# The second keys' sigmoid by way of the hyperbolic tangent, with a new order of turns, in a two-block transformer kernel

## What was changed

ScalarE takes the hyperbolic tangent of half the argument in place of the exponential of its negative; VectorE then does one operation, (t + 1) times 0.5, in place of an addition and a reciprocal, so the step `K2T_1` and its semaphore wait are gone. The orders of turns of all five engines are new, with new places at the period's start; the number of turns of each unit on each engine is as before.

```diff
-DVE_STEPS = ["ln0_stats", "ln0_agg", "ln0_eps", "X", "Qm", "bd1", "K2T_1", "K2T",
+DVE_STEPS = ["ln0_stats", "ln0_agg", "ln0_eps", "X", "Qm", "bd1", "K2T",
...
 PERIOD = {
-    "sp": "BBDDDCDAAAACCCBBBBDDDDADAAACACCBCBDBBCACA",
+    "sp": "ABDDDDAAAACCCCBBBBDDDAAADDCCACCBBBBAADCCB",
...
-    "dve": "DCCDCCCAACDAAACDAACBACBDACDDCACBBCBBBDBCACAADCBBBDBCCDBCADCACDDAACDCABACACABCDDDDCDBABAADDAB"
...
+    "dve": "CDDABAADAACBAADBDBABBBDACADCCDCCBCCDDCCAADBCBDABCCDBCADDCADCDDBAADCCBACBAACACBDCDBDDBDAAAABD"
...
 BEGIN = {
-    "pe": {"A": (1, 1), "B": (47, 0), "C": (0, 1), "D": (5, 1)},
-    "dve": {"A": (2, 1), "B": (58, 0), "C": (60, 0), "D": (8, 1)},
+    "pe": {"A": (1, 1), "B": (48, 0), "C": (0, 1), "D": (4, 1)},
+    "dve": {"A": (2, 1), "B": (58, 0), "C": (0, 1), "D": (4, 1)},
...
-                    A(K2T[u], S[:, D:2 * D].rearrange("p (t n) -> p t n", t=LT), ACT.Exp,
-                      scale=-0.02 / D ** 0.5).then_inc(*I(u, "K2T"))
+                    A(K2T[u], S[:, D:2 * D].rearrange("p (t n) -> p t n", t=LT), ACT.Tanh,
+                      scale=0.01 / D ** 0.5).then_inc(*I(u, "K2T"))
...
-            def sigmoid_of_exp(u, t, step):
-                v.tensor_scalar(t, t, 1.0, None, ALU.add).then_inc(*I(u, step + "_1"))
-                dve.wait_ge(dve_done[u], at(dve_done, u, step + "_1"))
-                v.reciprocal(t, t).then_inc(*I(u, step))
...
-                    sigmoid_of_exp(u, K2Tf[u], "K2T")
+                    v.tensor_scalar(K2Tf[u], K2Tf[u], 1.0, 0.5, ALU.add, ALU.mult).then_inc(*I(u, "K2T"))
```

More of the change, by code:

```diff
@@ L78 @@
 PERIOD = {
-    "sp": "BBDDDCDAAAACCCBBBBDDDDADAAACACCBCBDBBCACA",
[L80 to L86, removed]
-    "dve": "DCCDCCCAACDAAACDAACBACBDACDDCACBBCBBBDBCACAADCBBBDBCCDBCADCACDDAACDCABACACABCDDDDCDBABAADDAB"
-          "ADDCBBCCBCDCBAABCCDDABBACBCDBBABCDCCAADDBBACBBBADDBBADABBCCCDBDBBDDDACABDDCADDCBBBDAAAAACCDD"
-          "BCBCACABDAACDCACADADCBBBABCBADCCDABABDBBCDDDDCDABACBBDDCDDABADAAABCDACBB",
+    "sp": "ABDDDDAAAACCCCBBBBDDDAAADDCCACCBBBBAADCCB",
+    "pool": "CADDCCBCCABBACDDBAADCCCCBDADDDDACADCAAACADCBCBABBCBDBBBBADDBBCADACADDCABCABCABBDCBDABCADADDB"
+          "CDAADBAACB",
+    "act": "ABAABDACCCDACCBCADACDCBBBDCBCBACBDDBDAABCACDBCBDDDDDADAACDAAABCACBCCBCDACDBDBCABBDBABDDCABCD"
+          "CABDDDCADADBCCBADDBCAACABACBADBCCCADABDCCBBABBBABABDCDCACBDDADDA",
+    "pe": "BABABABDACBCACDCADAACDBDCDDBCBAADBCCDACCDCADCBACADCDDBAABCACDBBDCBDBBADDBDDABDBACDCAADABACBB"
+          "CCDAACDDCABDDBCDCBADCAABDBDCAABBCCCACDBBDACBDCAADDCBDDCBDABBADCBACBDBCABBDACACADDCAACDBADBCC"
+          "BDACBBABBAABBCADBACCCDBCDACD",
+    "dve": "CDDABAADAACBAADBDBABBBDACADCCDCCBCCDDCCAADBCBDABCCDBCADDCADCDDBAADCCBACBAACACBDCDBDDBDAAAABD"
+          "DABBCDDBCDBCDCDBBAACBAABDBCBACDCACADDBBBCABBDCCADBABADCBCBCBCADDADBCBDDACDBDCBDBDBDAADAADACC"
+          "CCCBAABCDCBAADCCDDACAABBBBBACDCABBDCABADBDDCBBBDDCACDBABAABAABCACADDCCCC",
 }
 BEGIN = {
[5 rows of a table removed]
[5 rows of a table added]
 }
```

## The computation

```
Q = (X @ q1_w.T).reshape(b, l, H, d);  K = (X @ k1_w.T).reshape(b, l, H, d)
...
Wc = jnp.cumsum(W * R / Gc, axis=1) * Gc
O1 = jnp.einsum('blhd,blhde->blhe', Q, Wc)
E = V[:, 1:] - O1[:, :-1]
...
K2 = X[:, :-1] @ k2_w.T
K2 = jax.nn.sigmoid(K2 / math.sqrt(dim) * 0.02).reshape(b, l - 1, H, d)
W2 = jnp.cumsum(K2[..., :, None] * E[..., None, :], axis=1)
O2 = jnp.einsum('blhd,blhde->blhe', Qm, W2)
```

## The kernel as it stood

| what | value |
|---|---|
| time, median of 3 runs | 1938.15 us (1937.24 to 1939.44) |
| the profiled execution's own time | 1937.04 us |
| its span | 1935.3 us |
| TensorE matmuls | 1849.8 us busy, 96% |
| TensorE weight loads (overlapped) | 1405.8 us, 73% |
| VectorE | 1569.2 us, 81% |
| ScalarE | 1068.5 us, 55% |
| GpSimd | 715.2 us, 37% |
| the chain that ended last | TensorE 60%, VectorE 25%, issue 9%, GpSimd 4%, ScalarE 2% |

### Its profile

How to read it: one execution, slowest core, us unless ns; L and a number is a source line. 1 busy time by engine, 2 the same in 40 slices (tenths; PEclk the granted TensorE clock), 3 DMA queues, 4 the chain that set the end, 5 groups by cost and what they waited for, 6 DMA issues and landing times.

```text
span 1935.3 us, 40692 instructions
## 1 busy us (share of the span) xinstructions
PE 1849.8 (96%) x14976; PEld 1405.8 (73%) x14976; DVE 1569.2 (81%) x4819; ACT 1068.5 (55%) x2572; POOL 715.2 (37%) x1073
## 2 busy tenths in 40 slices
PE   6999999999999999999999999999999999999998
PEld 4568865878758787587875878658786687866877
DVE  7977899668996789967899678996789867899675
ACT  3356655565465654656545565455654556546563
POOL 3633255322552225422254222542226422264221
PEclk8999999999999999999999999999999999999999
DMA  7010100101000010010100101001010010100101
GB/s 232 2 38 24 56 20 2 38 25 57 18 12 31 21 57 18 12 38 17 55 18 13 37 28 50 12 14 37 28 54 7 14 36 28 54 7 14 36 27 36
DMA packets 60341, 64.02 MB, mean 33 GB/s; under 512 B 17116, under 2 KB 42224, under 8 KB 60144
## 3 DMA queue, kind: packets, MB, share of 16 engines
q1 hardware_dynamic: 55536, 57.24, 8.9%
q10 hardware_dynamic: 4608, 4.20, 0.6%
HBM read 19.43 MB, written 4.19 MB: 12 GB/s over the span
## 4 chain that ended last, share of the span: by engine, by line
PE 60%; DVE 25%; issue 9%; POOL 4%; ACT 2%; DMA 0%; SPq 0%; POOLq 0%; DVEq 0%; ACTq 0%
PE psum L938 11%; PE psum L849 7%; PE psum L950 6%; PE psum L907 5%; PE psum L916 5%; PE psum L890 5%; PE psum L839 4%; DVE big L993 4%; PE psum L872 4%; PE psum L696 3%; DVE V L1005 2%; PE psum L856 2%; PE psum L823 1%; PE psum L897 1%; POOL zz L526 1%
## 5 line engine op out<-in xcount | busy, mean ns | idle before, releaser
L409 POOL TENSOR_TENSOR rstd<-ve,mhalf 128x1 f32<-128x1 f32 x192 | 106.3, 554 | 739.6 <-DVE ve L1207 482.6
L938 PE MATMUL psum<-hT,w 128*128 128x128 f32 x2560 | 325.3, 277 | 3.7 <-DVE big L1224 2.8
L938 PEld LDWEIGHTS psum<-hT,w 128*128 128x128 f32 x2560 | 304.4, 191 | 23.2 <-issue 15.6
L557 ACT ACTIVATE big<-big,gr 128x256 f32<-128x256 f32 (+1 forms) x512 | 294.3, 579 | 25.0 <-DVE gr L1171 23.8
L526 POOL TENSOR_TENSOR zz<-zz,mhalf 128x16 f32<-128x16 f32 x64 | 186.4, 2913 | 144.9 <-DVE zz L1125 144.9
L849 PE MATMUL psum<-wqkv,hT 128*128 128x512 f32 x512 | 231.5, 595 | 0.0
L557 ACT ACT_TABLE_LOAD x172 | 220.7, 1283 | 3.8 <-PEq L1254 0.8
L557 ACT ACTIVATE big<-psum 128x512 f32<-128x512 f32 (+2 forms) x192 | 135.7, 720 | 139.6 <-PE psum L849 134.3
L1165 DVE CUSTOM_DVE_ANT_0 big<-psum,band 128x256 f32<-128x256 f32 (+1 forms) x512 | 186.9, 402 | 28.2 <-issue 26.7
L557 ACT ACTIVATE hT<-psum 128x256 f32<-128x256 f32 x128 | 49.0, 383 | 240.3 <-PE psum L830 131.7
L950 PE MATMUL psum<-w,big 128*128 128x256 f32 x768 | 178.2, 382 | 3.5 <-DVE big L1224 3.1
(11 more groups left out here) (143 smaller groups left out, 3702.2 us busy)
## 6 DMA issues: line engine op xcount, KB each, us to landing
K<-K SPq DMA_DIRECT2D x64, 256.0 KB, 2.4
V<-V SPq DMA_DIRECT2D x64, 256.0 KB, 2.5
K<-x SPq DMA_DIRECT2D x32, 128.0 KB, 2.3
x<-x SPq DMA_DIRECT2D x32, 128.0 KB, 2.3
out<-V ACTq DMA_DIRECT2D x32, 128.0 KB, 1.8
w<-w SPq DMA_DIRECT2D x6, 640.0 KB
hT<-X SPq DMA_DIRECT2D x64, 56.0 KB, 1.9
wqkv<-wqkv SPq DMA_DIRECT2D x2, 1536.0 KB
```

Source lines behind the costliest of these rows:

```text
L409: g.tensor_tensor(rstd[u][:, :], ve[u][:, :], mhalf[:, 0:1], ALU.pow).then_inc(*I(u, name))
L557: return nc.scalar.activation(out_, in_, func, **kw)
L938: ins = mm(S[:, c + n * P:c + (n + 1) * P], w1_s[l][:, k, o + j * P:o + (j + 1) * P], hT[u][:, k, 1:P + 1], start=k == 0, stop=k == KD - 1)
```

## Expected

The prediction took TensorE to bound the kernel, losing time mainly to waits for VectorE in the first block's attention. 3 us a turn over 8 turns gave 24 us: 1938 - 24 = 1914 us, between 1889 and 1938.

## Measured

The kernel needs nearly the same time, 0.47% less.

| | before | after |
|---|---|---|
| time, median of 6 runs | 1937.99 us (1936.9 to 1939.44) | 1928.82 us (1926.91 to 1930.76) |
| ratio to before, 95% interval | | 0.9953 (0.9941 to 0.9964) |
| the profiled execution's own time and its span | 1937.04 us, 1935.3 us | 1929.12 us, 1927.4 us |
| VectorE busy | 1569.2 us | 1513.9 us |
| ScalarE busy | 1068.5 us | 1007.0 us |

The kernel is 9.2 us faster, a gain clear of its interval, and well under half of the 24 us that were forecast.

What follows compares the result with a forecast made beforehand.

Steps and rivals of the forecast that it cites:

- TensorE sets the time, and what it loses it loses in the first block's stretch behind VectorE: First block's attention, 100 us a turn: TensorE is busy 93.35 us, idle 6.65, waiting for VectorE (busy 95.12).
- The change takes 56.1 us of reciprocals from VectorE: Reciprocal at L1005, in the first block's stretch: 32 times 1753 ns go, 7.0 us a turn.
- Tables of its own for the tangent might cost ScalarE up to 41 us: ScalarE's tangent: if it needed its own tables, up to 32 loads of 1283 ns on an engine 55% busy.
- Half of VectorE's relief reaches TensorE, 3 us in each of 8 turns, 24 us: TensorE's waits in the first block's stretch: about half of VectorE's 7.0 us a turn is gained.
- The new orders move the waits about: Turns of all engines: the new order with slack shifts TensorE's waits, a reason to take half; no size given.
- Fill and drain may give or take a few us: Start and end of the run: a few us either way.
- The strongest way to the other side, a TensorE turn ahead of a result that isn't ready: New orders of all engines: 2 us more wait a turn, relief spent, 1954 us; slower by over 0.2% chance 0.17.

## Review

### Why the forecast had the direction right and the size wrong

The main cause of the measured outcome: the arithmetic pays 15.0 us and the new orders of turns take 5.9 us of it back. With the tangent and the old orders the kernel took 1922.96 us, with both 1928.82 us, before the change 1937.99 us.

**TensorE sets the time, and what it loses it loses in the first block's stretch behind VectorE.** Right for the kernel before: of 40.0 us of its waits in six periods (a period is one turn of all four units, some 240 us), 37.4 us were for VectorE.

**The change takes 56.1 us of reciprocals from VectorE.** Right: its busy time fell by 55.3 us, to 1513.9 us. That all of it lies in that stretch is not quite so: one of the four reciprocals of a period runs at 949 us, ahead of the stretch from 960 us on.

**Tables of its own for the tangent might cost ScalarE up to 41 us.** They did not come. With the tangent alone the loads stayed at 172, and with the new orders they fell to 128. The Trainium skill, ScalarE: Activation LUTs, in the section on table sets, lists tanh in the set of exp, so that one after the other needs one load; the 172 loads agree. The 44 loads that went, 56.5 us of ScalarE (220.7 less 164.2), bought no time that the traces show.

**Half of VectorE's relief reaches TensorE, 3 us in each of 8 turns, 24 us.** This is the step that failed; the term was mis-sized. With the tangent and the old orders a period fell by 1.3 us (239.89 to 238.55), less than a fifth of the 7.0 us of reciprocals in it. The forecast compared two totals, VectorE's relief and TensorE's idle time in the same stretch. The traces show that a reciprocal counted only where it stood between VectorE's last pause and a wait of TensorE. Three of a period's four did, those within the stretch, ahead of two waits for the first pass's result, 1.06 and 1.22 us long. The second of these went. Of the first, 0.59 us stayed, as VectorE now idles there 1.59 us for ScalarE, and TensorE, coming sooner, waits 0.73 instead of 0.25 us for one of the masks: 1.2 us in all. The wait for the second pass's values stayed at 1.26 us a period (7.5 us in six), since VectorE works without a pause for 29.4 us ahead of it and no reciprocal stands in there. With half of the first block's masks besides (the other scores left unmasked), another 47.8 us less on VectorE, the period fell by 1.7 us more, to 236.81: the masks' own waits fell from 13.2 to 3.5 us in six periods, the others stayed at 4.5 us (first pass's result) and 7.6 us (values).

**The new orders move the waits about.** The forecast took this as a reason for the half and gave it no price of its own, and it had one. With the new orders a period of full clock takes 239.50 us, 1.0 us more than the 238.49 us of the tangent with the old ones. TensorE's 40.1 us of waits in six periods are now mostly for GpSimd (19.2 us) and ScalarE (13.9 us), where the old orders with the tangent had 31.9 us in all, 29.3 of them for VectorE. A part of these waits is turns of TensorE close behind those of the other two engines: two waits in a period, of 0.47 and 0.57 us, follow a transpose that ScalarE copies in 0.38 us and TensorE reads at once, and they were the same when half of the masks were left out of the changed kernel (53.6 us less on VectorE). GpSimd's largest wait has VectorE behind it as well: GpSimd idles 4.38 us for VectorE's result ahead of it, and with half of the masks the waits for it fell from 11.2 to 5.7 us in six periods. Of the 33.1 us behind both engines 27.9 remained in that run, in part as other waits grew. With GpSimd's spreading of the softmax's reciprocals cut from 1.04 to 0.40 us, TensorE's wait for it fell by 1.2 us a period, and the period by the same 1.2 us. In four of the six periods the clock fell besides, which cost 0.6 to 1.0 us each (240.07 to 240.46 us against 239.5). So the six periods together are 0.8 us longer than before the change.

**Fill and drain may give or take a few us.** They gave all of the gain: 8.7 us in the profiles (495.95 to 487.26 us outside the six periods). The sum had put them at nothing, and the periods, from which it took its 24 us, gave nothing: that the direction came out right is in so far luck. With the tangent alone they gave 6.1 us, and the six periods 8.0. At most 2.0 and 2.4 us of these are the clock. From the first matmul on, at 8.1 us, the kernel before had 14.5 us at 1.2 GHz in its first 60 us, the whole change 10.6 us and the tangent alone 9.7 us, by the trace's clock records and the length of the first matmuls ahead of them (8 of L741 take 2.06 us there and 1.06 us later); at half the clock half of the time is lost. The rest is largely the start's other waits: up to 135 us TensorE's waits add up to 24.9 us before and to 18.1 us after.

**The strongest way to the other side, a TensorE turn ahead of a result that isn't ready.** It came about, at 1.0 us a period and the clock's drops besides. With VectorE unrelieved it would have decided the outcome: the new orders with the old sigmoid took 1975.72 us, 37.7 us slower than before.

What stays open: which of the new orders' single placements costs most beyond the one that was tried, and what in the new orders, beside the clock, shortens the start. How the waits for GpSimd divide between VectorE's lateness and the distance of the turns isn't shown either. A kernel with the tangent and an order in which both kinds of wait are absent was not tried.

### What to carry to other kernels

Work taken off a busy engine pays only where it stood between that engine's last pause and a wait of the bottleneck. So list the bottleneck's waits one by one, and go back from each to the pause: if the work isn't in there, the wait stays, however busy the engine is, and if it is, look for the result of a third engine that will be waited for next. Time a new order of turns and the operation that it was made for apart, since here the one hid 5.9 of the other's 15.0 us, and after an order is made anew look for waits behind the engines that it was not made for. When a schedule repeats, measure one period and the ends separately: here the period hardly changed and the ends gave the gain.

### What the runs showed of the hardware

TensorE's clock fell to 1.2 GHz for a short while in the middle of steady work. It did so in all four traces with the new orders, once in a period: in four of the six periods for the whole change, in five with half of the masks, in six for the other two. It did so in no such period of the three traces with the old orders. Ten us before such a drop and ten us with it, as windows of the trace after:

```profile
725.20:735.20 10.00, 8.25 (x53) 5.99 (x51) 9.52 (x29) 5.33 (x12) 4.26 (x9) 1.00 0.11 28
735.20:745.20 10.00, 10.00 (x138) 7.50 (x138) 7.53 (x21) 3.57 (x9) 5.97 (x10) 0.83 0.01 2
```

TensorE was never idle for long ahead of it. Three waits, none above 0.81 us (0.97 us in the trace with half of the masks), stood within a few us, with small matmuls between them (timeline of TensorE, the same place; start, us, what, and in brackets the wait):

```profile
732.58 0.37 PE L780 MATMUL psum<-logG,tri 128*128 128x16 f32 x2 [0.65 <-issue]
732.79 0.38 PE L781 MATMUL psum<-acc,ones 128*128 128x16 f32 x2
733.97 0.44 PE L787 MATMUL psum<-ident,hn 128*128 128x128 f32 x2 [0.81 <-POOL hn L464]
734.70 0.71 PE L704 MATMUL psum<-qT,S 128*128 128x128 f32 x4 [0.29 <-POOL VE L470]
735.34 1.83 PE L710 MATMUL psum<-big,VE 128*32 128x128 f32 x32
```

The 32 matmuls of L710 then take 1.83 us, where they take 1.08 us at full clock (740.18 us in the same trace). The same cluster of waits stands in the periods without a drop, too, so it does not decide the drop alone. Whether it is the cause was not tried.
